# The order of steps in the first attention: K nearer to Q, spreads, values and the next input a unit earlier, the turn of the weights a unit later

## The chip, the cores and the metric

The kernel runs on one core of a Trainium2 chip. The metric is the device time of one execution in microseconds (us); 1603.97 us is the median of three runs before the change.

## What is computed

Four layers follow one another on x of 8 x 512 x 128: a causal attention, a small feed-forward layer with a time shift, a second attention with position slopes, and a mixture of eight experts. Each adds the normalised result to x. The change touches the first attention alone, which takes only the diagonal of the softmax: each token is weighted by its own probability.

```python
Q = jnp.einsum('bmd,hdk->bhmk', x, P_q)
K = jnp.einsum('bmd,hdk->bhmk', x, P_k)
V = jnp.einsum('bmd,hdv->bhmv', x, P_v)
logits = jnp.einsum('bhmk,bhnk->bhmn', Q, K) * math.sqrt(D_K)
logits = jnp.where(causal[None, None], logits, -jnp.inf)
key_weights = jax.nn.softmax(logits, axis=-1)
o = jnp.einsum('bhmm,bhmv->bhmv', key_weights, V)
y = jnp.einsum('bhmv,hdv->bmd', o, P_o)
...
x = x + _layernorm(_L0_attn_ref(_layernorm(x, axis=-1), L0_attn_P_q, L0_attn_P_k, L0_attn_P_v, L0_attn_P_o), axis=-1)
```

There are 8 batches of 512 tokens, 16 heads of 64 columns.

## The kernel before

Each engine has its own list of instructions, written by hand, and waits on semaphores. The first attention goes in turns, one per batch (turns 0 to 7) and two more that finish the last batches (8 and 9). A turn has 32 units: 8 pairs of heads times 4 tiles of 128 query rows. Unit u is tile u % 4 of pair u // 4; its scores are 128 x 128, 256, 384 or 512 columns wide, by tile, for each of the two heads.

For every unit, TensorE makes the scores (L1384) in one of three score buffers (unit_ps 0, unit_ps 1, score_ps) once VectorE has read the unit three before. VectorE masks them and takes the maximum of each row (the custom instruction of L1057, called a reduction here), ScalarE takes the exponential (L751, two instructions), GpSimd cuts out the diagonal (L632, L637), and at the third unit of a pair VectorE adds up the diagonal of the pair before (L1040, diag).

Between units, further steps are dropped in at places that `plan` fixes by number: `put(u, step, off, n)` says that in the turn of batch b, at unit u, every engine does its part of the step for batch b + off. On TensorE and VectorE the steps come behind the unit's own instructions, on ScalarE ahead of them. Steps of one unit run in the order in which they were put.

- q and k: three matmuls each (L1293 to L1295) make Q or K of the next pair. ScalarE copies Q out (L719, q_all), VectorE copies K (L1019, k_all). Scores of a pair wait for both copies.
- v: the same three matmuls for the values of pair j; ScalarE copies them (L724, vt).
- turn_w: four transposes of the softmax weights of the batch before (L1317), copied by ScalarE (L727, wgt_rows). VectorE makes these weights (wgt_parts, L1075) at the end of a turn.
- spread: one matmul (L1322) that spreads the weights of the last batch over the columns of pair j; VectorE multiplies by the values (L1024, vw).
- yt, turn_y, y_copy: ScalarE copies the projection out of the batch before last (L730), TensorE turns it (L1326), ScalarE copies it (L735).
- post_stats and post_add: VectorE's statistics of that result (L930 to L936) and its sum onto x (L968, L971). pre_stats, pre_norm and turn_x: the same statistics of the next batch, its normalised form xn (L950), its transpose (L1300), which ScalarE and VectorE split into xt_hi (L710) and xt_lo (L959). The next batch's first q and k at unit 30 need xt_lo.

Two PSUM banks hold all of these: proj_ps 0 takes q, k (but pair 0's), turn_w and turn_x, proj_ps 1 takes v, spread, turn_y and the projection out (L1335), which stands at the head of a turn. Before TensorE writes a bank it waits until the step that wrote it last has been read (`wait_read`): after v for the copy vt, after spread for vw, after q for q_all, after k for k_all. TensorE's list is in order, so that wait holds up all scores behind it.

Of the kernel before, what the change touches and what calls it, by code (L numbers as in the profile page):

```python
# [23 lines left out]
NT = T // P  # L24
# [27 lines left out]
def build(nc, a, out):  # L52

    with ExitStack() as ctx:
# [254 lines left out]
        def plan(b, act=False):  # L309

            steps = [[] for _ in range(UNITS)]

            def put(u, step, off, n=0):
                if not isinstance(b, int) or 0 <= b + off < B:
                    steps[u].append((step, off, n))

            put(1, "turn_w", -1)
            put(1, "yt", -2)
            put(2, "turn_y", -2)
            put(3, "y_copy", -2)  # L320
            put(6, "post_stats", -2)
            put(10, "post_add", -2)
            for j in range(PAIRS):
                put(5 + 3 * j + act, "spread", -1, j)

                put(j if isinstance(b, int) and b == 0 else 7 + 3 * j, "v", 0, j)
            for c in range(PAIRS - 1):
                put(NT * c, "q", 0, c + 1)
                put(NT * c + 2, "k", 0, c + 1)
            put(19, "pre_stats", 1)  # L330
            put(21, "pre_norm", 1)
            put(29, "turn_x", 1)
            put(30, "q", 1, 0)
            put(30, "k", 1, 0)
            return steps
# [273 lines left out]
        def _(pool):  # L609
# [315 lines left out]
        def _(dve):  # L925
# [111 lines left out]
            def attention_turn(b):  # L1037
# [716 lines left out]
```

How the kernel before makes its waits and increments, by code:

```python
        @block.sync  # L520
# [23 lines left out]
            sp.dma_start(ones_dist[:], a["ones_dist"]).then_inc(rest_in, 16)  # L544
            sp.dma_start(neg_is_lo[:], a["neg_is_lo"]).then_inc(rest_in, 16)
            sp.dma_start(row_is_lo[:], a["row_is_lo"]).then_inc(rest_in, 16)
            sp.dma_start(wr_raw[:], a["L1_ffn_Wr"]).then_inc(rest_in, 16)
            sp.dma_start(first[:], a["first"]).then_inc(rest_in, 16)
            for g in range(GROUPS):
                for odd in range(2):
                    sp.dma_start(row_raw[:, g, odd::2], a["slot_rows"][:, 2 * g + odd, odd::2]).then_inc(qk_in, 16)
            sp.dma_start(row_raw[:, GROUPS:], a["slot_rows"][:, 2 * GROUPS:]).then_inc(qk_in, 16)
            sp.wait_ge(s["pool_const"], 2)
            for r in (0, 2):
                for i, n in enumerate(("L1_attn_bv", "L1_attn_bo", "L1_ffn_rb")):
                    sp.dma_start(bias_raw[r:r + 1, P * i:P * i + a[n].shape[0]], a[n].rearrange("(o p) -> o p", o=1)).then_inc(bias_in, 16)
# [6 lines left out]
                        for n, part in enumerate("qk"):  # L564
                            w = src(part).rearrange("p (g h d) -> p g h d", g=GROUPS, d=HD)
                            sp.dma_start(dst[:, GROUPS * n + g, :, at], w[:, g]).then_inc(qk_in, 16)
            into_slots(wqk_raw[:], lambda n: a["L1_attn_W" + n])
            sp.wait_ge(qk_in, N_QK)
            for p in (0, 2):
                into_slots(row_raw[p:p + 1], lambda n: a["L1_attn_b" + n].rearrange("(o d) -> o d", o=1))
```

## Time and profile before

| | |
|---|---|
| median of three runs (range) | 1603.97 us (1603.4 to 1607.52) |
| the profiled execution | 1611.14 us, of which the span from first to last instruction is 1609.3 |
| busy share of the span | TensorE 88%, VectorE 66%, ScalarE 54%, GpSimd 35% |
| mean granted clock of TensorE | 0.879 |
| scores of the first attention | from 23 to 527 us of the span |

A busy share is a mean over four layers that are limited in different ways, and matmuls are pipelined, so a busy TensorE need not be one at its best. For a change of order, what tells is which wait ends last at each place. In a timeline row the bracket at the end gives the idle time of that engine ahead of the instruction and what ended it.

### The profile page before, as it was taken

Reading aid. Unit: us, or ns where it says so; the run is one execution under the profiler, and the core shown is the slowest. Engines: PE = TensorE matmul, PEld = TensorE weight load, DVE = VectorE, ACT = ScalarE, POOL = GpSimd, SP = SyncE. Lnnn points to the kernel's source line nnn. Section 1 sums busy time; section 2 is a strip of 40 time slices with the busy share of each in tenths; the row PEclk is TensorE's granted clock in tenths of the full one; section 3 lists DMA queues with packets and bytes.
Section 4 is the critical chain, followed back from the end, with each engine's and each line's share of the span. In section 5 each row is a group of like instructions: output and inputs, shape, how many; then the busy total and the mean of one; then the engine's idle time right before and its main releaser. Section 6 shows DMA issues by size and latency. Waiting matters only on the chain.

```text
span 1609.3 us, 32104 instructions
## 1 busy us (share of the span) xinstructions
PE 1419.0 (88%) x10666; PEld 847.8 (53%) x10666; DVE 1055.5 (66%) x3037; ACT 869.0 (54%) x1995; POOL 563.5 (35%) x738
## 2 busy tenths in 40 slices
PE   5888899989999576899998999899977999999997
PEld 3444444444444254555555555555545777777775
DVE  4886877977878487655656546565426676767665
ACT  5776767767768131254545444454445554555553
POOL 2765655656557142000000000000002465555555
PEclk9999999998999687587878767787678999999999
DMA  7100000000000000000000000000001000000000
GB/s 146 22 4 1 1 1 0 0 0 0 0 0 1 0 20 1 2 3 3 2 3 3 3 3 2 3 3 3 3 2 51 1 7 7 7 0 7 7 7 13
DMA packets 40265, 13.81 MB, mean 9 GB/s; under 512 B 23440, under 2 KB 39836, under 8 KB 40148
## 3 DMA queue, kind: packets, MB, share of 16 engines
q1 hardware_dynamic: 40148, 12.27, 3.4%
q8 instruction: 71, 1.16, 0.3%
q14 instruction: 46, 0.38, 0.1%
HBM read 9.64 MB, written 2.10 MB: 7 GB/s over the span
## 4 chain that ended last, share of the span: by engine, by line
PE 44%; issue 23%; POOL 15%; DVE 13%; ACT 3%; SPq 1%; POOLq 1%; DMA 1%; ACTq 0%; DVEq 0%
POOL act_lo L691 7%; PE proj_ps L1487 6%; POOL on_diag L632 5%; PE proj_ps L1293 5%; PE unit_ps L1530 4%; PE unit_ps L1526 3%; PE proj_ps L1295 3%; PE proj_ps L1294 3%; PE proj_ps L1335 3%; PE unit_ps L1384 2%; DVE negmax L1174 2%; POOL diag_parts L637 2%; PE score_ps L1530 2%; DVE qa L1138 1%; DVE probs L1057 1%
## 5 line engine op out<-in xcount | busy, mean ns | idle before, releaser
L751 ACT ACTIVATE probs<-probs,negmax 128x128 f32<-128x128 f32 (+3 forms) x512 | 282.4, 554 | 74.5 <-DVE negmax L1057 74.2
L632 POOL TENSOR_TENSOR on_diag<-probs,ident 128x256 f32<-128x256 f32 x256 | 188.9, 738 | 173.8 <-ACT probs L751 172.0
L1174 DVE TENSOR_REDUCE negmax<-unit_ps 128x2 f32<-128x768 f32 (+3 forms) x160 | 132.3, 848 | 140.6 <-PE unit_ps L1530 140.6
L691 POOL TENSOR_TENSOR act_lo<-act_s,act_hi 128x512 fp32r<-128x512 f32 x128 | 164.1, 1289 | 143.8 <-ACT act_hi L886 143.5
L853 ACT ACTIVATE pt<-unit_ps 128x256 f32<-128x256 f32 (+1 forms) x192 | 114.4, 632 | 138.0 <-PE unit_ps L1530 135.3
L1057 DVE CUSTOM_DVE_ANT_0 probs<-unit_ps,mask_row 128x128 f32<-128x128 f32 (+3 forms) x352 | 154.3, 485 | 35.0 <-PE unit_ps L1384 30.1
L1384 PE MATMUL unit_ps<-k_all,q_all 64*128 64x128 f32 (+3 forms) x704 | 140.3, 492 | 18.7 <-DVE k_all L1019 12.1
L615 POOL TENSOR_TENSOR prstd<-pvar,power 128x4 f32<-128x4 f32 x32 | 32.3, 1009 | 334.5 <-DVE pvar L936 334.5
L1526 PE MATMUL unit_ps<-sub_bf 32*128 32x96 bf16 (+3 forms) x2816 | 116.3, 221 | 36.4 <-DVE qa L1138 26.4
L1246 DVE TENSOR_TENSOR act_f<-silu,unit_ps 128x512 f32<-128x512 f32 x144 | 97.4, 685 | 72.1 <-ACT silu L902 67.4
L902 ACT ACTIVATE silu<-unit_ps 128x512 f32<-128x512 f32 x144 | 85.2, 597 | 108.7 <-PE unit_ps L1295 100.6
L615 POOL TENSOR_TENSOR rstd<-var,power 128x4 f32<-128x4 f32 x32 | 32.9, 1028 | 315.6 <-DVE var L936 315.0
L1526 PEld LDWEIGHTS unit_ps<-sub_bf 32*128 32x128 bf16 x2816 | 82.5, 107 | 109.2 <-issue 59.3
L1174 DVE TENSOR_REDUCE negmax<-score_ps 128x2 f32<-128x256 f32 (+2 forms) x96 | 71.8, 776 | 86.9 <-PE score_ps L1530 86.9
L637 POOL TENSOR_TENSOR diag_parts<-on_diag 128x128 f32<-128x128 f32 x256 | 117.4, 459 | 22.9 <-POOL on_diag L632 5.6
L1487 PE MATMUL proj_ps<-pt,va 128*32 128x512 f32 (+3 forms) x1024 | 122.7, 587 | 2.6 <-DVE ao L1149 2.6
L1293 PE MATMUL unit_ps<-xt_hi,e_hi 128*128 128x512 f32 x288 | 116.1, 403 | 1.5 <-DVE wr_lo L1210 1.5
L1293 PE MATMUL proj_ps<-xt_hi,w_hi 128*128 128x512 f32 x192 | 96.1, 501 | 23.0 <-DVE xt_lo L959 12.1
L1295 PE MATMUL unit_ps<-xt_hi,e_lo 128*128 128x512 f32 x288 | 113.7, 395 | 0.0
L1294 PE MATMUL unit_ps<-xt_lo,e_hi 128*128 128x512 f32 x288 | 113.5, 394 | 0.0
L1384 PEld LDWEIGHTS unit_ps<-k_all,q_all 64*128 64x128 f32 x704 | 57.3, 192 | 87.1 <-issue 55.5
L886 ACT CAST act_hi<-act_s 128x512 fp32r<-128x512 f32 x128 | 78.5, 618 | 42.9 <-DVE act_s L1253 41.0
(227 smaller groups left out, 3215.1 us busy)
## 6 DMA issues: line engine op xcount, KB each, us to landing
x<-in_L_attn_x SPq DMA_DIRECT2D x8, 256.0 KB, 4.5
out<-x SPq DMA_DIRECT2D x8, 256.0 KB, 2.3
qa<-negmax_rows SPq DMA_DIRECT2D x64, 8.0 KB
w_raw<-in_L_attn_P_q SPq DMA_DIRECT2D x1, 512.0 KB, 5.0
w_raw<-in_L_attn_P_k SPq DMA_DIRECT2D x1, 512.0 KB, 6.9
w_raw<-in_L_attn_P_v SPq DMA_DIRECT2D x1, 512.0 KB, 7.5
po_raw<-in_L_attn_P_o SPq DMA_DIRECT2D x1, 512.0 KB, 4.3
e_raw<-in_L_ffn_Wg SPq DMA_DIRECT2D x4, 128.0 KB, 2.3
```

The source lines that it names most:

```text
L632: nc.gpsimd.tensor_tensor(on_diag[:, u % 2], probs[:, u % NP, :, P * t:P * (t + 1)], ident[:].unsqueeze(1).broadcast_to([P, 2, P]), ALU.mu ...
L637: nc.gpsimd.tensor_tensor(diag_parts[:, c % 2, t], on_diag[:, u % 2, :, 0:P // 2], on_diag[:, u % 2, :, P // 2:P], ALU.add).then_inc(s["di ...
L691: nc.gpsimd.tensor_tensor(act_lo[:, n % NA, i], (act_s if n else act_f)[:, i], act_hi[:, n % NA, i].bitcast(F32), ALU.subtract).then_inc(s ...
L751: nc.scalar.activation(probs[:, u % NP, i, 0:w], probs[:, u % NP, i, 0:w], ACT.Exp, bias=negmax[:, t, 2 * c + i:2 * c + i + 1], scale=-1.0 ...
L1057: v.tensor_tensor_reduce(probs[:, u % NP, i, 0:w], score_units[u % NU][:, i, 0:w], mask_row[:, T - w:T], -1.0, BEYOND, ALU.add, ALU.min, n ...
L1174: v.tensor_reduce(negmax[:, t, GH * g + 2 * pair:GH * g + 2 * pair + 2], fill_ps(2 * (SLOTS * g + u))[:, :, at:at + P * (t + 1)], AX_X, AL ...
L1293: mm(dst, lhs[0], rhs[0], start=start, stop=False, skip_group_check=True)
L1294: mm(dst, lhs[0], rhs[1], start=False, stop=False, skip_group_check=True)
L1295: return mm(dst, lhs[1], rhs[0], start=False, stop=stop, skip_group_check=True)
L1384: ins = mm(score_units[u % NU][:, i, 0:w], q_all[rows, c % 2, P * t:w], k_all[rows, c % 2, 0:w], start=True, stop=True, skip_group_check=True)
L1487: ins = mm(proj_ps[1][SLOT * i:SLOT * (i + 1), P * j:T], va[:, j, GH * g + i], pt[:, g % 2, i, j, P * j:T], start=j == 0, stop=j == NT - 1 ...
L1526: mm(unit[:, i, mask_at + cols.start:mask_at + cols.stop], sub_bf[rows, 0, part], sub_bf[rows, mask, part, cols], start=start and r == 0, ...
```

## The change

Six numbers of the plan change. K of the next pair moves from the third unit of a pair to the second, straight behind Q. Spread j moves from unit 5 + 3j to 4 + 3j, values j from unit 7 + 3j to 6 + 3j (in turn 0 values stay at unit j). turn_x moves from unit 29 to 28, turn_w from unit 1 to 2. Nothing is added or taken out, and every engine's list has as many instructions as before.

```diff
-            put(1, "turn_w", -1)
             put(1, "yt", -2)
+            put(2, "turn_w", -1)
             put(2, "turn_y", -2)
...
-                put(5 + 3 * j + act, "spread", -1, j)
-
-                put(j if isinstance(b, int) and b == 0 else 7 + 3 * j, "v", 0, j)
+                put(4 + 3 * j + act, "spread", -1, j)
+
+                put(j if isinstance(b, int) and b == 0 else 6 + 3 * j, "v", 0, j)
...
-                put(NT * c + 2, "k", 0, c + 1)
+                put(NT * c + 1, "k", 0, c + 1)
...
-            put(29, "turn_x", 1)
+            put(28, "turn_x", 1)
```

On TensorE, units 9 to 12 of a turn before: L1384 are the scores of units 9, 10, 11 and 12, the two groups of L1293 to L1295 are values 1 and K of pair 3, L1322 is spread 2.

```order
L1384 MATMUL unit_ps<-k_all,q_all 128x256 x2
L1384 MATMUL unit_ps<-k_all,q_all 128x384 x2
L1293 MATMUL proj_ps<-xt_hi,w_hi 128x512
L1294 MATMUL proj_ps<-xt_lo,w_hi 128x512
L1295 MATMUL proj_ps<-xt_hi,w_lo 128x512
L1293 MATMUL proj_ps<-xt_hi,w_hi 128x512
L1294 MATMUL proj_ps<-xt_lo,w_hi 128x512
L1295 MATMUL proj_ps<-xt_hi,w_lo 128x512
L1384 MATMUL score_ps<-k_all,q_all 128x512 x2
L1322 MATMUL proj_ps<-wgt_rows,pair_rows_r 128x512
L1384 MATMUL unit_ps<-k_all,q_all 128x128 x2
```

The same units after, where the last row is the first matmul of values 2:

```order
L1384 MATMUL unit_ps<-k_all,q_all 128x256 x2
L1293 MATMUL proj_ps<-xt_hi,w_hi 128x512
L1294 MATMUL proj_ps<-xt_lo,w_hi 128x512
L1295 MATMUL proj_ps<-xt_hi,w_lo 128x512
L1293 MATMUL proj_ps<-xt_hi,w_hi 128x512
L1294 MATMUL proj_ps<-xt_lo,w_hi 128x512
L1295 MATMUL proj_ps<-xt_hi,w_lo 128x512
L1384 MATMUL unit_ps<-k_all,q_all 128x384 x2
L1322 MATMUL proj_ps<-wgt_rows,pair_rows_r 128x512
L1384 MATMUL score_ps<-k_all,q_all 128x512 x2
L1384 MATMUL unit_ps<-k_all,q_all 128x128 x2
L1293 MATMUL proj_ps<-xt_hi,w_hi 128x512
```

Values 1 and K now stand ahead of unit 10's scores, spread 2 ahead of unit 11's, and values 2 right behind unit 12's.

On VectorE, from post_add (L968, L971) at unit 10 to vw 2 (L1024) before; L1057 are unit 11's two reductions with the reading of their results:

```order
L968 TENSOR_SCALAR delta<-y_tokens,pmv,prstd 128x128 x4
L971 TENSOR_TENSOR x<-x,delta 128x512
L1019 COPY k_all<-proj_ps 128x512
L1040 TENSOR_REDUCE diag<-diag_parts 128x4x2
L1057 ISA probs,negmax<-score_ps,mask_row 128x512
L1057 ISA negmax 128x1
L1057 ISA probs,negmax<-score_ps,mask_row 128x512
L1057 ISA negmax 128x1
L1024 TENSOR_TENSOR vw<-vt,proj_ps 128x512
```

And after, from the copy of K at unit 9 on:

```order
L1019 COPY k_all<-proj_ps 128x512
L1057 ISA probs,negmax<-unit_ps,mask_row 128x384
L1057 ISA negmax 128x1
L1057 ISA probs,negmax<-unit_ps,mask_row 128x384
L1057 ISA negmax 128x1
L968 TENSOR_SCALAR delta<-y_tokens,pmv,prstd 128x128 x4
L971 TENSOR_TENSOR x<-x,delta 128x512
L1024 TENSOR_TENSOR vw<-vt,proj_ps 128x512
L1040 TENSOR_REDUCE diag<-diag_parts 128x4x2
```

K's copy has moved ahead of unit 10's reductions and of post_add; vw 2 has moved from behind unit 11's reductions to directly behind post_add.

## Rows read from the trace of the kernel before

**Rows 1.** Busy time by stretch, one row per turn, turns 2 to 6.

```profile
core 0: us, PE busy (x) PEld busy (x) DVE busy (x) ACT busy (x) POOL busy (x), PEclk, DMA share, GB/s
145.70:211.60 65.90, 59.72 (x238) 28.62 (x238) 50.86 (x186) 46.23 (x148) 39.92 (x66) 0.95 0.00 1
211.60:274.90 63.30, 56.69 (x237) 27.31 (x236) 50.87 (x186) 46.01 (x148) 39.90 (x66) 1.00 0.00 0
274.90:339.40 64.50, 58.19 (x237) 28.00 (x236) 50.86 (x186) 46.12 (x148) 39.88 (x66) 0.97 0.00 0
339.40:406.20 66.80, 60.94 (x239) 29.46 (x238) 50.89 (x186) 46.31 (x148) 39.90 (x66) 0.92 0.00 0
406.20:471.10 64.90, 58.26 (x239) 27.96 (x238) 50.97 (x186) 46.01 (x148) 39.90 (x66) 0.97 0.00 0
```

**Rows 2.** Groups by line, 0 to 700 us: busy, mean ns, idle before and releasers.

```profile
L1384 PE MATMUL unit_ps<-k_all,q_all 64*128 64x128 f32 (+3 forms) x704 | 140.3, 492 | 18.7 <-DVE k_all L1019 12.1 <-issue 6.0 <-DVE negmax L1057 0.5
...
L1293 PE MATMUL proj_ps<-xt_hi,w_hi 128*128 128x512 f32 x192 | 96.1, 501 | 23.0 <-DVE xt_lo L959 12.1 <-DVE w_lo L1086 7.0 <-DVE vw L1024 2.1
```

**Rows 3.** Timeline of TensorE in turn 4: start us, us, instruction [idle before <-releaser].

```profile
287.86 0.49 PE L1384 MATMUL score_ps<-k_all,q_all 64*128 64x128 f32 x4 [0.50 <-DVE k_all L1019]
...
289.60 1.35 PE L1384 MATMUL unit_ps<-k_all,q_all 64*128 64x256 f32 x8
...
292.47 1.13 PE L1384 MATMUL score_ps<-k_all,q_all 64*128 64x512 f32 x4
293.53 0.50 PE L1322 MATMUL proj_ps<-wgt_rows,pair_rows_r 32*128 32x512 f32 x1
295.71 0.49 PE L1384 MATMUL unit_ps<-k_all,q_all 64*128 64x128 f32 x4 [1.68 <-DVE k_all L1019]
...
317.97 0.49 PE L1384 MATMUL unit_ps<-k_all,q_all 64*128 64x128 f32 x4 [0.73 <-DVE k_all L1019]
...
329.71 0.47 PE L1293 MATMUL proj_ps<-xt_hi,w_hi 128*128 128x512 f32 x1 [1.65 <-DVE xt_lo L959]
```

**Rows 4.** Timeline of VectorE, units 10 and 11 of turn 4.

```profile
291.06 0.55 DVE L1057 CUSTOM_DVE_ANT_0 probs<-unit_ps,mask_row 128x384 f32<-128x384 f32 x1
...
292.01 1.86 DVE L968 TENSOR_SCALAR delta<-y_tokens,pmv,prstd 128x128 f32<-128x128 f32 x4
...
294.79 0.68 DVE L1019 COPY k_all<-proj_ps 128x512 f32<-128x512 f32 x1
295.39 0.67 DVE L1040 TENSOR_REDUCE diag<-diag_parts 128x8 f32<-128x512 f32 x1
295.99 0.68 DVE L1057 CUSTOM_DVE_ANT_0 probs<-score_ps,mask_row 128x512 f32<-128x512 f32 x1
...
297.20 0.68 DVE L1024 TENSOR_TENSOR vw<-vt,proj_ps 128x512 f32<-128x512 f32 x1
```

**Rows 5.** Timeline of ScalarE, unit 11 of turn 4 and the Q copy behind it.

```profile
296.70 0.72 ACT L751 ACTIVATE probs<-probs,negmax 128x512 f32<-128x512 f32 x1 [2.42 <-DVE negmax L1057]
...
298.13 0.56 ACT L719 COPY q_all<-proj_ps 128x512 f32<-128x512 f32 x1
```

**Rows 6.** Timeline of VectorE, turn 4: pre_stats, what follows it, and pre_norm.

```profile
311.31 0.87 DVE L930 BATCH_NORM_STATS2 st<-x 128x6 f32<-128x128 f32 x4
...
312.75 0.29 DVE L1057 CUSTOM_DVE_ANT_0 probs<-score_ps,mask_row 128x128 f32<-128x128 f32 x1
...
314.47 1.71 DVE L950 TENSOR_SCALAR xn<-x,mv,rstd 128x128 f32<-128x128 f32 x4
```

**Rows 7.** Timeline, turns 0, 1 and 8: Q copies of ScalarE, waits of TensorE.

```profile
47.99 0.56 ACT L719 COPY q_all<-proj_ps 128x512 f32<-128x512 f32 x1
...
52.96 0.56 ACT L719 COPY q_all<-proj_ps 128x512 f32<-128x512 f32 x1
...
63.77 0.49 PE L1384 MATMUL unit_ps<-k_all,q_all 64*128 64x128 f32 x4 [3.20 <-issue]
...
84.52 0.74 PE L1317 MATMUL proj_ps<-ident,wgt_parts 128*32 128x128 f32 x4 [3.59 <-DVE wgt_parts L1075]
...
530.80 0.66 PE L1326 MATMUL proj_ps<-ident,yt 128*128 128x128 f32 x4 [1.14 <-ACT yt L730]
```

## Prediction, made before the changed kernel ran

> **What bounds the kernel now.** I read the busy shares by turn first, then which waits of TensorE recur, then three queues side by side over one turn. In the first attention a turn (one batch, 32 units) takes 63.3 us where the granted clock stays at 1.00, and TensorE is busy for 56.7 us of it against 50.9 on VectorE and 46.0 on ScalarE [rows 1]. TensorE works through its list in order, so a turn is TensorE's work plus its gaps, and the gaps are 6.6 us. Some two thirds of them have two causes [rows 2]: scores that wait for the copy of K (12.1 us in all on the tile unit_ps alone), and the next turn's Q that waits for xt_lo (12.1 us, once in each of seven turns). Rows 3 show them in one turn: 1.68 us ahead of unit 12, 0.73 ahead of unit 24, 1.65 ahead of the next Q; a further 0.50 stands ahead of unit 8. Rows 4 say why unit 12 waits: K of pair 3 is copied at 294.79, behind post_add, which runs from 292.01 to 294.79. Turns in which the clock falls are longer: 65.9, 64.5, 66.8 and 64.9 us at 0.95, 0.97, 0.92 and 0.97 [rows 1], 8.9 us in all over 63.3.
>
> **The change part by part.** No instruction is added or removed, and no DMA moves; every term is a wait that goes or comes. I walked one steady turn through the three queues with the durations of rows 3 to 6, from the first score to the projection out.
>
> *K one unit earlier.* K's copy now precedes post_stats (unit 6), post_add (unit 10) and pre_norm (unit 21 to 22), so the waits of 0.5, 1.68 and 0.73 go: 2.9 us a turn. But on TensorE the three K matmuls (0.8 to 0.9 us, half of the 1.55 below and an overlap) now stand ahead of the score of the third unit of each pair, and VectorE gets that score later. At unit 10 this is V and K together, some 1.55 us (290.95, the end of the scores of units 9 and 10, to 292.47) [rows 3]. At present units 9 and 10 are scored back to back and VectorE starts post_add early; that head start is what is given up.
>
> *Spread and values one unit earlier.* Spread 2 moves from unit 11 to unit 10, where VectorE does post_add first; values 2 move from unit 13 to 12, and they write the PSUM bank that spread 2 occupies until VectorE has made vw. From the end of unit 10's score VectorE needs its reduction 0.95 (291.06 to 292.01), post_add 2.78 (to 294.79) and vw 0.68: 4.4 us [rows 4]. TensorE in that time has spread 0.50, the score of unit 11 1.06 and of unit 12 about 0.45 [rows 3]: 2.0 us. So values 2 wait **2.4 us**, and Q of pair 4 and all later scores are queued behind them. Then spread 3 waits for ScalarE to copy values 2, which stands behind the exponentials of unit 11, and those behind post_add as well: after vw VectorE does diag 0.60 and its first reduction, the exponential starts 0.71 after that began, two take 1.43, the copy 0.56 [rows 4, 5]; less the 0.08 by which vw's end overlaps, 3.2 us, against 2.2 of TensorE work (two projections 1.55, one score 0.6). Another **1.0 us**. Where before 1.68 was lost, 3.4 is lost.
>
> The same shape returns at units 19 to 25. From the score of unit 19 on, VectorE has its reduction 1.21, vw 0.60, pre_stats 1.44, reductions of 0.43 and 0.69 (my estimate by width from 0.95 and 1.21), K's copy 0.60, pre_norm 1.65 (1.71 with its overlap), a reduction 0.95 and vw 0.68, together 8.25 [rows 4, 6]. TensorE has two spreads, five scores of 0.42 to 1.06 (0.21 per 128 columns, from the 1.06), and Q, V and K, about 7.0. Values 6 wait **1.3 us**, and spread 7 behind ScalarE's copy of them **1.0 us**. At unit 9 values 1 wait for vw 1: from unit 6's score on, VectorE has 0.95, post_stats (as pre_stats, 1.44), diag 0.60, unit 7's 1.21 and vw 0.68, or 4.9, against values 0, Q, a spread and three scores, 4.3: **0.6**. At unit 4 spread 0 waits for ScalarE's y_copy, which it no longer trails by a unit: from turn_w's end copies of 0.56 and 0.56 with unit 2's two exponentials between them (1.2, by width from 1.43), against turn_y 0.4 and the scores of units 3 and 4: **0.45**.
>
> *The input turned one unit earlier.* ScalarE's xt_hi now stands ahead of unit 28's exponentials instead of behind them, but ScalarE is later by the slip above: from VectorE's first reduction of unit 27 on, 0.71, 1.43, copy 0.56, xt_lo 0.68 and some 0.3 of hand-overs, 3.7, against 2.8 for the rest of values 7, the turn and three scores. Of the 1.65 wait [rows 3] about **0.9** stays.
>
> *Sum of a steady turn.* New waits 2.4 + 1.0 + 1.3 + 1.0 + 0.6 + 0.45 + 0.9 = 7.65; gone 2.9 + 1.65 = 4.55; net 3.1, and the many short waits of 0.2 to 0.3, for V's copy above all, come out 0.4 lower in the walk. I take **+2.7 us** a turn. Six turns (2 to 7) have it: **+16.2**. From below, the walk could be off by half of the two later stalls (1.2 us); from above, by the 0.4 just taken off and 0.6 of further slip: 1.5 to 3.7 a turn, 9 to 22.
>
> *The first turn.* From pair 3 on ScalarE sets its pace, 4.97 us from one Q copy to the next (47.99 to 52.96) [rows 7]. K must wait for that copy, and now the third score follows K. The loop becomes wait 0.15, K 0.9, score 0.92, reduction 0.95, diag 0.60, start of the exponential 0.71, two of them 1.43, copy 0.56: 6.2. That is 1.2 for each of three pairs, 3.6 us; K 6 now goes ahead of pre_norm, so the wait of 3.20 at unit 24 [rows 7] largely goes, but pre_norm still delays unit 22's reduction. I take **+2.7** (bounds 0 and +3.7).
>
> *The weights turned one unit later.* In turn 1 the turn of the weights waits 3.59 us for VectorE [rows 7]; K 1 (0.9) and unit 2's score (0.84) now run in that wait: **−1.7**. In turns 2 to 7 the projection out at the head of the turn covers the weights either way: nothing, and were that cover gone the wait of turn 1 would come back. In the last turns yt is copied ahead of wgt_rows, which can take up to 1.1 us off one wait [rows 7]: −0.5. Turn 1 has no post_stats and no post_add; its gains and stalls balance in the walk.
>
> *The clock.* The four falls above cost 1.2 to 3.5 us each [rows 1]. They came in four of the five turns of rows 1, though the waits are alike in all five, so a turn's waits alone don't say where the clock falls. I take no change; bounds: all falls gone, −8.9, or 3.5 in each of six turns, +12. The Trainium skill, "TensorE: Matmul & The Clock Gate", section "A second HAM failure mode: psum-queue depth-cycling", has it that short idles between groups of matmuls, as banks are cycled, make the clock go back and forth and cost throughput. The trace agrees for four turns and not for the one with 6.6 us of gaps at 1.00 [rows 1]; by the rule the sum would be 12 us higher, by that turn it stays.
>
> **Sum.** 16.2 + 2.7 − 1.7 − 0.5 = +16.7 us. The profiled execution took 1611.1 us (span 1609.3 and 1.8 around it), 7.2 above the median of 1604.0, and would become 1627.8; the median 1620.7.
>
> **The rivals.**
> (A) Faster. The removed waits are gone and nothing takes their place, because VectorE, busy 50.9 of 63.3 us [rows 1], absorbs its lateness. Then six turns gain 4.55 each: 27 us, 1577. It decides if values 2 don't wait for vw 2, that is if post_add (2.78) were over before TensorE has done three short steps (2.0). Against it stand the rows: post_add can't begin before unit 10's score, which now comes after V and K. The Trainium skill, "Perfetto Trace Analysis", section "Optimization Strategy", advises to find the gaps of the engine that limits, see what each waits for, and let that start sooner. The trace agrees that the gaps end with K's copy; by that rule alone the time is that of this rival.
> (B) No change. The slip at units 12 and 13 is half of what I find (1.2), and with fewer short waits the clock's falls go too: 6 × 1.5 + 0.5 = +9.5, less 8.9, 1604.5.
> (C) More than forecast. Each steady turn falls to the lower clock after unit 12: 16.7 + 12 = +29, 1633. For it: longer waits than now, close together; against it: a wait that comes while the clock is low absorbs part of it.
>
> **How the numbers follow.** Forecast 0.66, with its own range of 1612 to 1628; A 0.12, B 0.10, C 0.12. The range is 1604 to 1638: below B's time, above the steady turn's upper bound (22) with the same 0.5 of the other terms and the clock's upper bound (12), which is 34.5 over the median. It leaves out A, and little else. Within 0.3% (4.8 us) is about what can be told from no change. Faster by more 0.13, within 0.10, slower by more 0.77.
>
> **What would show it.** In the changed profile the waits of scores for K's copy should be nearly gone from the grouped rows, and waits of the projection matmuls for vw should have grown from 2.1 us [rows 2] to above 20, with some 2.5 us at unit 12 directly after post_add. Spreads waiting for ScalarE's vt copy should reach about 2 us a turn. The wait for xt_lo should fall from 1.65 to about 0.9. A clean turn should take about 66 us, and in the first turn Q copies should be 6.2 us apart. If unit 12's projection starts without a wait, the forecast fails at its main term, and A holds.

## Result and profile after

| | before | after |
|---|---|---|
| median of six runs each, side by side (range) | 1606.29 us (1603.4 to 1607.52) | 1627.62 us (1614.93 to 1631.72) |
| ratio, 95% interval | | 1.0115 [1.0081, 1.015] |
| span of the profiled execution | 1609.3 us | 1625.5 us |
| mean granted clock of TensorE | 0.879 | 0.876 |
| turn 2 begins (projection out, L1335) | 138.1 us | 139.4 us |
| turns 2 to 7 | 383.5 us | 395.9 us |
| from there to the end of the first attention | 42.5 us | 39.5 us |
| the rest, with the same code in both | 1045.2 us | 1050.8 us |

The changed kernel is slower, by 0.8 to 1.5%. The ratios here and below leave out the few runs that were far slower than the others of the same kernel (the slowest, of the run after_split, took 2308 us). The end of the first attention is taken here as the first transpose of the next layer's input, the feed-forward's (L1430): 564.1 us before, 574.7 after. So of the 16.2 us between the two spans 10.6 lie in the first attention and 5.6 behind it.

The rows that answer to [rows 2], groups by line of the kernel after:

```profile
L1384 PE MATMUL unit_ps<-k_all,q_all 64*128 64x128 f32 (+3 forms) x704 | 141.1, 484 | 1.3 <-DVE negmax L1057 1.3
...
L1293 PE MATMUL proj_ps<-xt_hi,w_hi 128*128 128x512 f32 x192 | 96.5, 502 | 54.7 <-DVE vw L1024 29.6 <-ACT q_all L719 8.3 <-DVE xt_lo L959 8.3
...
L1322 PE MATMUL proj_ps<-wgt_rows,pair_rows_r 32*128 32x512 f32 x64 | 34.1, 532 | 23.8 <-ACT vt L724 11.6 <-DVE vw L1024 7.8 <-ACT y_tokens L735 4.4
```

The waits of scores for k_all are gone: 18.7 us of idle time ahead of L1384 on unit_ps have become 1.3. The idle time ahead of the projections (L1293) has gone from 23.0 to 54.7, and 29.6 of it ends with VectorE's vw, which released 2.1 before. Spreads (L1322) wait 11.6 for ScalarE's copy vt.

TensorE in turn 4, which answers to [rows 3]; start and length in us, at the end the idle time ahead and its releaser:

```profile
285.65 0.50 PE L1322 MATMUL proj_ps<-wgt_rows,pair_rows_r 32*128 32x512 f32 x1 [0.62 <-ACT y_tokens L735]
...
294.56 0.50 PE L1293 MATMUL proj_ps<-xt_hi,w_hi 128*128 128x512 f32 x1 [0.61 <-DVE vw L1024]
...
296.26 0.92 PE L1384 MATMUL unit_ps<-k_all,q_all 64*128 64x384 f32 x4
...
298.50 0.39 PE L1384 MATMUL unit_ps<-k_all,q_all 64*128 64x128 f32 x4
301.67 0.50 PE L1293 MATMUL proj_ps<-xt_hi,w_hi 128*128 128x512 f32 x1 [2.78 <-DVE vw L1024]
...
302.65 0.63 PE L1293 MATMUL proj_ps<-xt_hi,w_hi 128*128 128x512 f32 x1
303.08 0.63 PE L1294 MATMUL proj_ps<-xt_lo,w_hi 128*128 128x512 f32 x1
...
310.23 0.50 PE L1322 MATMUL proj_ps<-wgt_rows,pair_rows_r 32*128 32x512 f32 x1 [0.41 <-ACT vt L724]
...
324.46 0.50 PE L1293 MATMUL proj_ps<-xt_hi,w_hi 128*128 128x512 f32 x1 [1.50 <-DVE vw L1024]
...
327.68 0.50 PE L1322 MATMUL proj_ps<-wgt_rows,pair_rows_r 32*128 32x512 f32 x1 [0.92 <-ACT vt L724]
...
335.18 0.47 PE L1293 MATMUL proj_ps<-xt_hi,w_hi 128*128 128x512 f32 x1 [1.17 <-DVE xt_lo L959]
```

In order: spread 0 behind y_copy, values 1 behind vw 1, the scores of unit 10 and of unit 12, values 2 behind vw 2 with 2.78 us of idle time, two further matmuls, spread 4, values 6, spread 7, and Q of the next batch behind xt_lo. The two rows behind values 2 take 0.63 us for 128x512 where the same step takes 0.39 to 0.50 elsewhere: TensorE has fallen to the lower clock there (granted 0.50 from 302.3 to 305.6 us, that is 1.2 of 2.4 GHz). Such a stretch is called a fall here.

VectorE beside it, from the copy of K at unit 9 on, which answers to [rows 4]:

```profile
296.37 0.69 DVE L1019 COPY k_all<-proj_ps 128x512 f32<-128x512 f32 x1 [0.76 <-PE proj_ps L1295]
297.23 0.56 DVE L1057 CUSTOM_DVE_ANT_0 probs<-unit_ps,mask_row 128x384 f32<-128x384 f32 x1 [0.16 <-PE unit_ps L1384]
...
298.19 1.83 DVE L968 TENSOR_SCALAR delta<-y_tokens,pmv,prstd 128x128 f32<-128x128 f32 x4
300.05 0.96 DVE L971 TENSOR_TENSOR x<-x,delta 128x512 f32<-128x512 f32 x1
300.94 0.67 DVE L1024 TENSOR_TENSOR vw<-vt,proj_ps 128x512 f32<-128x512 f32 x1
```

K is copied at 296.37, ahead of post_add, and nobody waits for it. But unit 10's scores, alone behind V and K instead of at the tail of two units scored in a row, run from 296.26 to 297.2, post_add runs from 298.19 to 300.94, and vw 2, which values 2 need, only from there to 301.6. TensorE starts values 2 at 301.67.

Busy time by turn, turns 3 to 7, columns as in [rows 1]:

```profile
212.60:278.70 66.10, 57.47 (x237) 28.70 (x236) 51.41 (x186) 46.52 (x148) 39.61 (x66) 0.97 0.00 0
278.70:344.90 66.20, 57.59 (x239) 28.47 (x238) 51.49 (x186) 46.49 (x148) 39.65 (x66) 0.97 0.00 0
344.90:413.80 68.90, 60.29 (x237) 29.61 (x236) 51.77 (x186) 46.62 (x148) 39.62 (x66) 0.93 0.00 0
413.80:480.00 66.20, 57.59 (x239) 28.60 (x238) 51.42 (x186) 46.53 (x148) 39.63 (x66) 0.97 0.00 0
480.00:542.30 62.30, 56.57 (x227) 27.45 (x226) 47.36 (x169) 45.25 (x146) 38.52 (x65) 0.95 0.00 1
```

Three of turns 3 to 6 take 66.1 to 66.2 us at 0.97, one 68.9 at 0.93; turn 7, with less work, takes 62.3 at 0.95 against 57.6 before. VectorE is busy for 51.4 us of a turn, against 50.9 in [rows 1].

### The profile page after: what moved, and what is told of

Read it like the earlier page. It is cut to its first block, busy times and chain, and to the rows that moved or that the text cites. A ratio compares the mean times of both kernels' runs of the same rounds, so it can differ in the third digit from the quotient of the medians.

```text
span 1625.5 us, 32104 instructions
## 1 busy us (share of the span) xinstructions
PE 1420.3 (87%) x10666; PEld 853.5 (53%) x10666; DVE 1059.7 (65%) x3037; ACT 871.5 (54%) x1995; POOL 562.1 (35%) x738
## 4 chain that ended last, share of the span: by engine, by line
PE 43%; issue 25%; POOL 14%; DVE 11%; ACT 3%; SPq 1%; POOLq 1%; DMA 1%; ACTq 0%; DVEq 0%
POOL act_lo L691 7%; PE proj_ps L1487 7%; POOL on_diag L632 5%; PE proj_ps L1293 5%; PE unit_ps L1530 4%; PE unit_ps L1526 4%; PE proj_ps L1335 3%; PE proj_ps L1295 3%; PE proj_ps L1294 3%; DVE negmax L1174 2%; PE score_ps L1530 2%; POOL diag_parts L637 2%; ACT probs L751 2%; PE score_ps L1526 2%; DVE qa L1138 1%
## 5 line engine op out<-in xcount | busy, mean ns | idle before, releaser
L1057 DVE CUSTOM_DVE_ANT_0 probs<-unit_ps,mask_row 128x128 f32<-128x128 f32 (+3 forms) x352 | 156.0, 486 | 49.5 <-PE unit_ps L1384 44.2
L1526 PE MATMUL unit_ps<-sub_bf 32*128 32x96 bf16 (+3 forms) x2816 | 117.1, 224 | 33.6 <-DVE qa L1138 26.9
L1246 DVE TENSOR_TENSOR act_f<-silu,unit_ps 128x512 f32<-128x512 f32 x144 | 97.4, 685 | 72.2 <-ACT silu L902 67.4
L1293 PE MATMUL proj_ps<-xt_hi,w_hi 128*128 128x512 f32 x192 | 96.5, 502 | 54.7 <-DVE vw L1024 29.6
L1526 PEld LDWEIGHTS unit_ps<-sub_bf 32*128 32x128 bf16 x2816 | 83.4, 108 | 114.0 <-issue 58.6
L1384 PE MATMUL unit_ps<-k_all,q_all 64*128 64x128 f32 (+3 forms) x704 | 141.1, 484 | 1.3 <-DVE negmax L1057 1.3
L1487 PE MATMUL proj_ps<-pt,va 128*32 128x512 f32 (+3 forms) x1024 | 127.6, 606 | 2.6 <-DVE ao L1149 2.6
L1293 PE MATMUL unit_ps<-xt_hi,e_hi 128*128 128x512 f32 x288 | 116.1, 403 | 1.5 <-DVE wr_lo L1210 1.5
L1295 PE MATMUL unit_ps<-xt_hi,e_lo 128*128 128x512 f32 x288 | 113.7, 395 | 0.0
L1293 PEld LDWEIGHTS proj_ps<-xt_hi,w_hi 128*128 128x128 f32 x192 | 37.5, 195 | 114.6 <-DVE vw L1024 37.5
```

The lines of the kernel that those rows point to most:

```text
L1057: v.tensor_tensor_reduce(probs[:, u % NP, i, 0:w], score_units[u % NU][:, i, 0:w], mask_row[:, T - w:T], -1.0, BEYOND, ALU.add, ALU.min, n ...
L1293: mm(dst, lhs[0], rhs[0], start=start, stop=False, skip_group_check=True)
L1295: return mm(dst, lhs[1], rhs[0], start=False, stop=stop, skip_group_check=True)
L1384: ins = mm(score_units[u % NU][:, i, 0:w], q_all[rows, c % 2, P * t:w], k_all[rows, c % 2, 0:w], start=True, stop=True, skip_group_check=True)
L1487: ins = mm(proj_ps[1][SLOT * i:SLOT * (i + 1), P * j:T], va[:, j, GH * g + i], pt[:, g % 2, i, j, P * j:T], start=j == 0, stop=j == NT - 1 ...
L1526: mm(unit[:, i, mask_at + cols.start:mask_at + cols.stop], sub_bf[rows, 0, part], sub_bf[rows, mask, part, cols], start=start and r == 0, ...
```

## Experiments

Three theories went on record. **M**: VectorE's long steps, post_add above all, stand between a score that now comes late and the vw that frees the bank. **K**: the copies of Q and K on other engines hold the third score of a pair, wherever VectorE's steps stand. **C**: the clock. All ratios are to the kernel before on the same chip, with a 95% interval. A turn is measured here from one projection out (L1335) to the next.

| run | ratio | a steady turn, us at clock | end of first attention | the rest |
|---|---|---|---|---|
| before, first and second profile | 1 | 63.3 at 1.00 to 66.8 at 0.92; 64.9 at 0.97 | 564.1; 559.5 | 1045.2; 1038.4 |
| after, first and second profile | 1.0115 [1.0081, 1.015] | 66.1 at 0.97 to 69.0 at 0.93 | 574.7; 574.5 | 1050.8; 1050.9 |
| k_only | 1.0223 [1.0176, 1.027] | 66.0 at 1.00 to 70.5 at 0.92 | 586.8 | 1047.7 |
| sv_only | 1.0205 [1.0157, 1.0253] | 67.4 to 71.7 | 595.8 | 1045.1 |
| k_sv | 1.0219 [1.0179, 1.0259] | 69.3 to 72.0 | 601.9 | 1045.0 |
| after_tw1 | 1.0146 [1.0103, 1.0189] | 66.9 at 0.97 to 69.0 | 588.3 | 1035.2 |
| after_pa11 | 1.0036 [1.0009, 1.0062] | 63.5 at 1.00 to 64.0 at 0.97 | 556.4 | 1051.8 |
| after_pa11_pn23 | 0.9985 [0.9957, 1.0014] | 62.7 at 1.00 to 65.5 at 0.95 | 554.7 | 1054.5 |
| before_pa12 | 1.0048 [1.0026, 1.0071] | 64.9 at 0.97 | 560.3 | 1050.8 |
| tx_only | 0.9966 [0.9937, 0.9995] | 62.6 at 1.00, 63.8 at 0.97 | 552.9 | 1044.9 |
| after_split | 0.9944 [0.9917, 0.997] | 62.8 at 1.00 | 548.6 | 1042.0 |
| split | 0.981 [0.9776, 0.9843] | 59.8 at 1.00 | 526.7 | 1048.7 |

### K alone, and spreads and values alone

The kernel before with one part of the change each. k_only:

```diff
-                put(NT * c + 2, "k", 0, c + 1)
+                put(NT * c + 1, "k", 0, c + 1)
```

> Only K is moved, from the third unit of a pair to the second; all else as before. Theory M (VectorE's long steps, post_add above all, stand between a score that now comes late and the vw that frees the bank): the waits of scores for K's copy (0.50, 1.68, 0.73 us a turn) go, but unit 10's score comes later, so post_add does, and values 2 at unit 13 wait about 2.1 us for vw 2; a turn at the full clock is about 65 us against 63.3, the kernel about 10 us slower than before, ratio 1.006. Rival K (the whole loss is that K waits for ScalarE's copy of Q and holds up the third score, wherever VectorE's steps stand): all of the loss of the full change is here, ratio 1.0115. Rival C (the clock is what costs): turns at the full clock stay at 63.3.

sv_only:

```diff
-                put(5 + 3 * j + act, "spread", -1, j)
+                put(4 + 3 * j + act, "spread", -1, j)
-                put(j if isinstance(b, int) and b == 0 else 7 + 3 * j, "v", 0, j)
+                put(j if isinstance(b, int) and b == 0 else 6 + 3 * j, "v", 0, j)
```

> Only spread and values are moved one unit earlier; all else as before. Theory M: unit 10's score stays early, so values 2 hardly wait; but vw 2 now stands directly behind post_add and ahead of K's copy, so the score of unit 12 waits about 2.5 us for K's copy in place of 1.68; a turn at the full clock is about 64.5, ratio 1.004. Rival K: K is where it was, so the time is that of before, within 0.3%. Rival C: turns at the full clock stay at 63.3.

Both missed by size, under every theory: each part alone costs more than the whole change. Timeline of TensorE in k_only, one turn:

```profile
290.18 0.50 PE L1293 MATMUL proj_ps<-xt_hi,w_hi 128*128 128x512 f32 x1 [0.67 <-ACT wgt_rows L727]
...
304.02 0.70 PE L1293 MATMUL proj_ps<-xt_hi,w_hi 128*128 128x512 f32 x1 [1.23 <-ACT q_all L719]
...
312.47 0.50 PE L1293 MATMUL proj_ps<-xt_hi,w_hi 128*128 128x512 f32 x1 [0.76 <-DVE vw L1024]
...
334.55 0.54 PE L1293 MATMUL proj_ps<-xt_hi,w_hi 128*128 128x512 f32 x1 [1.39 <-DVE vw L1024]
...
345.65 0.77 PE L1293 MATMUL proj_ps<-xt_hi,w_hi 128*128 128x512 f32 x1 [2.26 <-DVE xt_lo L959]
```

And in sv_only:

```profile
306.29 0.49 PE L1384 MATMUL unit_ps<-k_all,q_all 64*128 64x128 f32 x4 [3.04 <-DVE k_all L1019]
...
330.02 0.49 PE L1384 MATMUL unit_ps<-k_all,q_all 64*128 64x128 f32 x4 [1.61 <-DVE k_all L1019]
```

With K alone the scores' waits for k_all go, but K 1 waits for the copy of the turned weights, another K for ScalarE's copy of Q (1.23), values for vw (0.76 and 1.39, where M had 2.1 for the first), and xt_lo comes 2.26 late instead of 1.65. With spreads and values alone the wait of unit 12 for k_all grows from 1.68 to 3.04, since vw 2 now runs ahead of K's copy as well, behind post_add. The waits tell the turn that stays at the full clock: in k_only's one such turn they sum to 9.1 us, against 6.6 in the one of before, and it takes 66.0 us against 63.3. They don't tell its other turns, which take 67.0 to 70.5 with falls.

### The two together, without the moves of turn_x and turn_w

```diff
-            put(2, "turn_w", -1)
+            put(1, "turn_w", -1)
             put(1, "yt", -2)
...
-            put(28, "turn_x", 1)
+            put(29, "turn_x", 1)
```

> The changed kernel with turn_x back at unit 29 and turn_w back at unit 1, so K, spreads and values alone. The K move alone measured 1.0223 and the spreads and values alone 1.0205. If the two simply add, this reads about 1.043 (1675 us). If they repair each other (a late K wait behind post_add goes when K is copied ahead of it, as the changed kernel's trace shows no k_all waits), it reads the changed kernel's 1.0115 plus what the two last numbers bring: K at unit 1 again waits for ScalarE's wgt_rows copy (0.67 us in the K-only trace), and the wait for xt_lo is again 1.9 to 2.3 instead of 1.17: about 1.6 us in each of six turns, 10 us, so 1636 us, ratio 1.018. A ratio over 1.03 speaks for simple addition, under 1.025 for repair.

Measured 1.0219: the parts don't add, as repair says, but it is 0.4% above what was worked out. after_tw1 puts only turn_w back:

> The changed kernel with turn_w alone back at unit 1. Changed kernel 1.0115, the same with turn_w and turn_x both back 1.0219. In that run K at unit 1 waits for wgt_rows, 0.67 us a turn, and xt_lo waits some 0.8 longer a turn. If the waits alone set the time, turn_w brings back 0.67 x 7 = 4.7 us: 1.0145. If turn_w is what made most of the 17 us between the two (spread 0 and y_copy behind it start elsewhere, or the clock falls more often), 1.018 to 1.022; if it is turn_x, 1.0115 to 1.014.

1.0146 is the value of the waits alone, but the profile says otherwise: the first attention ends 13.6 us later than in after, and the rest is 15.6 shorter. Of the 13.6, 4.8 come before turn 2 and 2.5 behind turn 7, which the waits of six turns don't contain:

```profile
87.26 1.01 PE L1317 MATMUL proj_ps<-ident,wgt_parts 128*32 128x128 f32 x4 [3.58 <-DVE wgt_parts L1075]
88.94 0.80 PE L1293 MATMUL proj_ps<-xt_hi,w_hi 128*128 128x512 f32 x1 [0.66 <-ACT wgt_rows L727]
```

This is turn 1. With turn_w at unit 1 its transposes wait 3.58 us (2.71 in after), K 1 waits 0.66 more for wgt_rows, and TensorE runs at the lower clock there, 128x512 in 0.80. So by this one profile turn_w's move is worth more in the first attention than its waits; in the profiled execution the short rest hides that. How the timed 1.0% of turn_w and turn_x divides between the two is therefore not settled.

### post_add one unit later in the changed kernel

```diff
-            put(10, "post_add", -2)
+            put(11, "post_add", -2)
```

> The whole change, and post_add moved from unit 10 to unit 11, that is behind vw 2. Theory M: the wait of 2.78 us of values 2 at unit 12 goes to nothing (vw 2 is over 1.6 us after unit 10's score, TensorE needs 2.0 to come to values 2); the later waits of 1.50 and 0.93 stay; a turn falls from 66.1 to about 63.2, the kernel by 17 us, to the time of before within 0.4%. Rival K: K and the scores stand as in the change, ratio 1.0115 as there. Rival C: no change of the turns at the full clock.

TensorE in turn 4 of this run:

```profile
297.45 0.50 PE L1322 MATMUL proj_ps<-wgt_rows,pair_rows_r 32*128 32x512 f32 x1 [0.93 <-ACT vt L724]
...
302.92 0.50 PE L1322 MATMUL proj_ps<-wgt_rows,pair_rows_r 32*128 32x512 f32 x1 [1.01 <-ACT vt L724]
...
317.15 0.50 PE L1293 MATMUL proj_ps<-xt_hi,w_hi 128*128 128x512 f32 x1 [1.50 <-DVE vw L1024]
```

The wait of 2.78 is gone, spreads 3 and 4 wait for vt (0.93 and 1.01) and values 6 still for vw (1.50). The turn falls by 2.6 us to 63.5, the first attention ends 18 us earlier, and the ratio comes from 1.0115 to 1.0036. That is what theory M expects in the place it named; K's 1.0115 is outside the interval. Moving pre_norm as well (21 to 23) was to take the 1.50:

> As the run with post_add at unit 11, and pre_norm moved from unit 21 to unit 23, that is behind vw 6. Theory M: the wait of 1.50 us of values 6 goes too, and with it most of the 0.93 of spread 7; a turn of about 61.3 us; the kernel at about 1593 us, ratio to before 0.991. Rival K: ratio 1.0115 as the change. Rival C: no change of the turns at the full clock.

It did, but 0.89 of the 0.93 ahead of spread 7 stayed, and the ratio is 0.9985, not 0.991: the one turn at the full clock takes 62.7 us, two others, at 0.95, take 65.5, longer than any turn of after_pa11. Here theory C has its case.

### The same single move in the kernel before

```diff
-            put(10, "post_add", -2)
+            put(12, "post_add", -2)
```

> The kernel before with one number changed: post_add from unit 10 to unit 12, behind K's copy of unit 10 and behind the reductions of unit 12. Theory M: the k_all wait of 1.68 us in each of seven turns goes, and post_add stands where no bank is read until vw 3 at unit 14: 1.68 x 7 = 12 us less, bounds 5 to 14 (part may turn into a wait for a score buffer at units 15 and 16), ratio 0.993. Rival K: K holds the third score wherever post_add stands, ratio 1.000.

A miss, with the sign wrong. TensorE in one turn:

```profile
287.86 0.49 PE L1384 MATMUL score_ps<-k_all,q_all 64*128 64x128 f32 x4 [0.50 <-DVE k_all L1019]
...
302.36 0.49 PE L1384 MATMUL unit_ps<-k_all,q_all 64*128 64x128 f32 x4 [2.13 <-DVE k_all L1019]
```

The wait for k_all has not gone. It has moved from unit 12 (1.68) to unit 16 (2.13), because the whole block of post_add, here from 296.01 to 299.28, and the steps queued behind it now stand ahead of the next copy of K (301.45). The turn is 64.9 us, the same as in the second profile of before, and the first attention ends 0.8 later than there. So a block on VectorE that is moved whole finds the next copy to hold up. By these profiles, what makes the run 0.5% slower does not lie in the first attention; the section on the unexpected returns to it.

### turn_x alone

```diff
-            put(29, "turn_x", 1)
+            put(28, "turn_x", 1)
```

> The kernel before with one number changed: turn_x from unit 29 to 28. The wait for xt_lo ahead of the next batch's first Q (1.65 us in turn 4 before, 1.17 in the changed kernel) should go down by 0.5 to 0.9 us in seven turns: 3.5 to 6 us, 1600 us, ratio 0.997, all else as before. The theory of VectorE's long steps and the rival of the K waits both say this; the theory that the clock takes back what a shorter wait gives says 1.000.

0.9966, as expected, by another way: the wait for xt_lo falls by 0.4 (to 1.24), but turns take 62.6 us at 1.00 and 63.8 at 0.97 in alternation, where the second profile of before has 64.9 at 0.97 throughout. Beside that profile most of the gain of turns 2 to 6, 9.1 us, is a fall of the clock that no longer comes in each turn (turn 7, with a long fall of its own, takes 61.1 instead of 57.6 and gives part of it back):

```profile
325.82 0.70 PE L1293 MATMUL proj_ps<-xt_hi,w_hi 128*128 128x512 f32 x1 [1.66 <-DVE xt_lo L959]
326.32 0.63 PE L1294 MATMUL proj_ps<-xt_lo,w_hi 128*128 128x512 f32 x1
```

These are Q and its second matmul in before's second profile, 1.66 us late and then at 0.63 instead of 0.39. In tx_only the same Q comes behind a wait of 1.24 and takes 0.47. A wait shorter by 0.4 and no fall behind it came together here in a single profile; that the one brought the other is not shown.

### VectorE's long steps cut up

The kernel before with post_add's four normalisations and its sum as steps of their own (post_delta, post_res), pre_norm in four (pre_xn):

```diff
-            put(6, "post_stats", -2)
-            put(10, "post_add", -2)
+            put(7, "post_stats", -2)
+            for t, u in enumerate((12, 13, 15, 16)):
+                put(u, "post_delta", -2, t)
...
+            put(17, "post_res", -2)
             put(19, "pre_stats", 1)
-            put(21, "pre_norm", 1)
-            put(29, "turn_x", 1)
+            for t, u in enumerate((21, 22, 23, 25)):
+                put(u, "pre_xn", 1, t)
+            put(28, "turn_x", 1)
...
+                elif step == "post_delta":
+                    if n == 0:
+                        dve.wait_ge(s["pn_rstd"], level("pn_rstd", 0, b, 1))
+                    v.tensor_scalar(delta[:, n], y_tokens[:, n], pmv[:, n, 0:1], prstd[:, n:n + 1],
+                                    ALU.subtract, ALU.mult).then_inc(s["pn_delta"], 1)
```

> The kernel before with VectorE's long steps cut up and spread out: post_stats from unit 6 to 7, post_add's four normalisations at units 12, 13, 15 and 16 and its sum onto x at unit 17, pre_norm's four parts at units 21, 22, 23 and 25, turn_x at unit 28; K, spreads and values stay where they were before. Theory M (VectorE's long steps, post_add above all, stand between a step and the read that frees its bank): the waits for k_all of 0.50 and 1.68, for vw of 0.73 and part of the one for xt_lo go, a turn at the full clock comes from 63.3 to 59.6 to 60.4 us, the time to about 1580, ratio 0.985. Rival K (K waits for ScalarE's copy of Q or holds up the third score wherever VectorE's steps stand): the k_all waits stay, ratio 0.997 from turn_x alone. Rival C (the clock takes back what is freed, as it did in the run with pre_norm moved): the waits go, turns at 2.4 GHz are short, but more stretches fall to a lower granted clock, ratio 0.993 to 1.000.

0.981 [0.9776, 0.9843]: faster than both kernels, 1577.9 us in the median. The turn of 59.8 us is theory M's, and the time is a little under its 0.985; C's 0.993 and K's 0.997 did not hold. The move of turn_x is part of this run and gave 0.9966 alone, so some 1.6% are left for the cutting and the new places of the pieces, which no run separates. Busy time of one stretch as long as a turn, then the longest waits of one turn of TensorE (line numbers are 12 higher in this kernel):

```profile
311.00:371.00 60.00, 56.49 (x237) 27.66 (x238) 50.15 (x188) 46.39 (x150) 39.83 (x66) 1.00 0.00 0
```

```profile
343.41 0.49 PE L1396 MATMUL unit_ps<-k_all,q_all 64*128 64x128 f32 x4 [0.31 <-DVE k_all L1022]
...
346.44 0.49 PE L1334 MATMUL proj_ps<-wgt_rows,pair_rows_r 32*128 32x512 f32 x1 [0.32 <-ACT vt L727]
...
368.06 0.47 PE L1305 MATMUL proj_ps<-xt_hi,w_hi 128*128 128x512 f32 x1 [1.24 <-DVE xt_lo L962]
```

VectorE is busy for 50.1 us of these 60, hardly less than the 50.9 of [rows 1]; only where its work stands has changed. The wait for k_all at unit 16 is 0.31, and every steady turn is at 1.00.

The same cut was then put into the changed order, with the pieces at units that this order leaves free (post_delta 11, 12, 14, 15, post_res 18, pre_xn 21, 23, 24, 26):

> The changed kernel's order of K, spreads, values, turn_w and turn_x with VectorE's long steps cut up as in the run split, but at units that this order leaves free: post_stats at 7, post_add's four normalisations at 11, 12, 14 and 15, its sum onto x at 18, pre_norm's four parts at 21, 23, 24 and 26. Theory M (what cost time in the changed kernel is VectorE's long steps between a step and its vw): the waits of 2.78 for v 2 and 1.50 for v 5 go, what stays is the wait for vt at spreads 3 and 7 (0.93 each) and for xt_lo (1.2), a turn 61 to 62.5 us, the time within 1% of split's, 0.981 to 0.99. Rival K (the order of the change has a cost of its own, whatever VectorE does): the time stays at or over the 1.0036 of the run with post_add at unit 11.

0.9944 lies between the two theories. Turns take 62.8 us at 1.00, 3.0 more than split's. Two rows of VectorE, post_stats at unit 7 and vw 1, and then the waits of TensorE:

```profile
283.71 0.87 DVE L933 BATCH_NORM_STATS2 pst<-y_tokens 128x6 f32<-128x128 f32 x4
...
285.10 0.68 DVE L1027 TENSOR_TENSOR vw<-vt,proj_ps 128x512 f32<-128x512 f32 x1
```

```profile
276.52 0.50 PE L1334 MATMUL proj_ps<-wgt_rows,pair_rows_r 32*128 32x512 f32 x1 [0.62 <-ACT y_tokens L738]
...
285.84 0.50 PE L1305 MATMUL proj_ps<-xt_hi,w_hi 128*128 128x512 f32 x1 [1.03 <-DVE vw L1027]
...
293.32 0.50 PE L1334 MATMUL proj_ps<-wgt_rows,pair_rows_r 32*128 32x512 f32 x1 [0.92 <-ACT vt L727]
...
314.70 0.50 PE L1334 MATMUL proj_ps<-wgt_rows,pair_rows_r 32*128 32x512 f32 x1 [0.94 <-ACT vt L727]
```

The waits of 2.78 and 1.50 for vw are gone, as M says. Spread 0 behind y_copy, values 1 behind vw 1, and spreads 3 and 7 behind vt have 0.62, 1.03, 0.92 and 0.94. The waits of at least 0.2 in this turn sum to 5.9 us, those of a turn of split to 3.3. Of this difference the 1.03 is still theory M's: vw 1 starts at 285.10, as soon as post_stats is over, which was not cut and in this order stands directly ahead of it. What is left, some 1.6 us a turn, lies for the most part with ScalarE's copies, y_copy and vt. So the changed order seems to have a cost of its own, but a smaller one than the 3 us. Why the copies vt come later in it is open: a spread and the values copied ahead of it stand one unit apart in both orders.

### Second profiles of both kernels

> The changed kernel once more, for a second profile. If the places in its first profile are typical, the first attention ends near 575 us of the span again, with waits of about 2.8 us for vw 2 and 1.5 for vw 5 in every turn, and the span is 1620 to 1630; if the part behind the first attention, whose code is the same, differs by more than 3 us from the first profile's 1051, then that part varies by itself and the timed difference can't be put on places to better than that.

> The kernel before once more, for a second profile: first attention ends at 564 us of the span and the rest takes 1045 if its first profile is typical (the changed kernel's second profile gave 574.5 and 1050.9 beside 574.7 and 1050.8 in its first). If so, 10.5 us of the difference lie in the first attention and 5.7 behind it. If this profile ends the first attention under 560, or the rest takes 1050, the places differ from run to run.

The changed kernel repeats to 0.2 us (574.5 and 1050.9). The kernel before does not: 559.5 and 1038.4, with steady turns of 64.9 at 0.97, each with the fall shown under turn_x alone. The first attention of after is thus 10.4 to 15.2 us longer by these profiles, and the rest 5.6 to 12.5.

## Why the prediction was right in its sum and where it missed

The time of 1621 against a ratio of 1.0115, which is 1622 on the median of 1604, agrees within the interval. The sum is made of other parts than predicted, and that it comes so near is in part luck: by the first profiles the first attention, for which +16.7 was forecast, gives 10.6, and 5.6 come from code that the sum left out.

**K's waits go: as predicted.** No score waits for k_all in the changed kernel.

**The new waits of a steady turn: as predicted.** In the order of the prediction's sum, forecast and turn 4 of after: values 2, 2.4 and 2.78; spread 3, 1.0 and none; values 6, 1.3 and 1.50; spread 7, 1.0 and 0.92; values 1, 0.6 and 0.61; spread 0, 0.45 and 0.62; xt_lo, 0.9 and 1.17. Forecast 7.65, measured 7.60; a wait of 0.41 ahead of spread 4 is not in the forecast. Spread 3's wait is the one that is missing in that turn, and the clock took it. In turns 2 and 4 the clock falls behind values 2, and spread 3 doesn't wait; in turns 3 and 6 spread 3 waits 0.93, the clock falls behind values 6, and spread 7 doesn't wait. Turn 3:

```profile
235.54 0.50 PE L1293 MATMUL proj_ps<-xt_hi,w_hi 128*128 128x512 f32 x1 [2.78 <-DVE vw L1024]
...
238.76 0.49 PE L1322 MATMUL proj_ps<-wgt_rows,pair_rows_r 32*128 32x512 f32 x1 [0.93 <-ACT vt L724]
...
257.85 0.79 PE L1293 MATMUL proj_ps<-xt_hi,w_hi 128*128 128x512 f32 x1 [1.50 <-DVE vw L1024]
258.44 0.63 PE L1294 MATMUL proj_ps<-xt_lo,w_hi 128*128 128x512 f32 x1
```

The slower matmuls run for the most part in time that TensorE would have waited, so such a fall costs little: from values 2 to spread 4 it is 8.56 us in turn 4, with the fall, and 8.10 in turn 3; from values 6 to the next Q 11.19 in turn 3, with the fall, and 10.72 in turn 4. Rival A fell with the 2.78, and B's 1604.5, which is no change, lies outside the interval. C's 1633 does too: the falls behind unit 12 came in turns 2, 4 and 5 and not in each, and the argument that the prediction held against C, that a wait at the low clock absorbs part of a fall, is what turns 2 and 4 show. The run after_pa11 shows the cause of the 2.78: with post_add behind vw 2 the wait is gone.

**The net of a turn, +2.7: the step that failed is "The clock. ... I take no change".** Most turns of after take 66.1 to 66.2 us with one short fall in each. Less the 0.46 that such a fall costs, a turn without one would take some 65.7 (an estimate from turns 3 and 4; none was profiled), 2.4 over the 63.3 of before and near the forecast. But the clock did change. In before's second profile each of turns 2 to 6 has a fall behind the wait for xt_lo and takes 64.9; in the first, four of five have falls. Over 63.3 a turn that is 7.9 and 9.4 us. In after, four short falls and a long one in turn 5 (behind values 2 again, 10.2 us long, 69.0 us for the turn) cost 5.1 over 65.7. Turn 7, at 0.95, takes 4.7 more than before. Turns 2 to 7 together cost 12.4 us (first profiles: 395.9 - 383.5) or 14.0 (second profile of before: 381.9), not 16.2.

**A term was missing.** The sum had nothing for the code behind the first attention, since nothing is changed there. It takes 5.6 to 12.5 us longer by these profiles; the last section says where.

**The first turn and turn_w: near the forecast by place, not by cause.** By place, the copy of Q at the first unit of turn 1 comes 2.6 us later in after (83.65 against 81.02), and turn 1 from there on takes 1.4 less, where +2.7 and -1.7 were forecast (4.4 later and 0.4 less by before's second profile). The parts are others. Q copies come 6.2, 7.1, 6.2 and 7.8 us apart, where 6.2 was forecast for three pairs:

```profile
42.90 0.50 PE L1293 MATMUL proj_ps<-xt_hi,w_hi 128*128 128x512 f32 x1 [0.61 <-ACT q_all L719]
...
49.08 0.50 PE L1293 MATMUL proj_ps<-xt_hi,w_hi 128*128 128x512 f32 x1 [1.76 <-ACT q_all L719]
...
88.78 0.61 PE L1317 MATMUL proj_ps<-ident,wgt_parts 128*32 128x128 f32 x4 [2.71 <-DVE k_all L1019]
```

These are K's projections of two pairs, each behind ScalarE's q_all, and the turn of the weights in turn 1. The loop of 6.2 is there, but slower passes and a fifth wait (70.20, 1.70 us) are added, and the clock is at 0.74 from 62 to 75 us (0.87 in after's second profile), against 0.85 and 1.00 in before's profiles. By after_tw1 turn 2 would begin at 144.2 without the move of turn_w, 6.1 later than in before's first profile, instead of the forecast 2.7: more than half of that comes in turn 1, whose gains and stalls the prediction let balance. The move of turn_w gives 4.8 back, instead of 1.7. The sum to turn 2, +1.0 forecast, is +1.3 by the first profiles and +4.0 by before's second.

**The tail: -0.5 forecast, -3.0 measured** (42.5 to 39.5; -2.7 by before's second profile). The wait of 1.14 for yt [rows 7] is gone whole, and the last projections out take 8.7 us at the clock they get instead of 10.1. Both are turn_w's: with it back at unit 1, after_tw1 has the 1.14 again, 9.8 for those projections, and a tail of 42.0.

**Where the clock falls.** Falls come behind waits here: behind values 2 (2.78) and values 6 (1.50) in after, behind unit 12's wait for k_all (1.68) and behind xt_lo (1.66) in before, in none of split's steady turns, whose longest wait is 1.24. Not each such wait brings one: turn 3 of before has 1.68 and 1.65 and stays at 1.00. The Trainium skill, "TensorE: Matmul & The Clock Gate", section "A second HAM failure mode: psum-queue depth-cycling", says that short idles between groups of matmuls make the clock go back and forth and cost throughput. The traces agree that it goes back and forth behind waits. How much that costs, though, went by what stands behind the fall: after waits longer than before and has the same 0.97 in most turns, and the extra 12 us of the forecast's other sum did not come in the first attention.

**A gap's cause that starts sooner.** K's copy came sooner, and the gap moved to the next bank, because on VectorE a step of 2.8 us stayed whole in front of something TensorE needs. The Trainium skill, "Perfetto Trace Analysis", section "Optimization Strategy", advises to let the dependency behind a gap start sooner, or complete faster. The change followed the first way; the second is nearer to what split does.

## What to carry to other kernels

Where an engine with an ordered list has a step that is several times longer than what its partner can run ahead, moving the partner's work only chooses who waits behind that step (before_pa12, k_only and sv_only each show another one). A better place for the step can help, as in after_pa11, where 1.0115 became 1.0036; cutting the step into pieces and spreading them gave, with turn_x a unit earlier, 1.9% here with the same amount of work. Parts of a re-ordering that share buffers do not add: two halves that cost 2% each cost 2% together, so each must be tried with the other. And a time difference of half a per cent can lie in code that is the same in both kernels, so compare the spans of the stages before explaining one.

## What was not expected of the hardware

The second attention has the same instructions in all these kernels, and yet the stretch that begins 130 us behind the end of the first attention runs at one of several clocks. Busy time of 70 us there, in the first profile of before, in after, and in before_pa12, whose first attention ends within 1 us of before's second profile:

```profile
694.10:764.10 70.00, 63.97 (x936) 36.86 (x936) 39.66 (x77) 35.27 (x55) 1.01 (x1) 0.82 0.01 3
```

```profile
704.70:774.70 70.00, 64.23 (x861) 36.99 (x861) 36.47 (x71) 32.90 (x52) 1.01 (x1) 0.72 0.01 3
```

```profile
690.30:760.30 70.00, 64.23 (x861) 36.96 (x858) 36.48 (x71) 32.89 (x52) 1.01 (x1) 0.72 0.01 3
```

The granted clock is 0.82 in one and 0.72 in the others, and 936 matmuls have run against 861. Both profiles of before have 0.82 and both of after 0.72, so in that stretch each kernel repeats its own. From its first to its last score (L1526) the second attention takes 555.7 and 549.0 us in before, 562.0 and 562.1 in after, 561.9 in before_pa12, and what follows it 413.3 to 413.8 in all profiles but two (417.0 in after_pa11, 416.3 in after_pa11_pn23). So most of what the rest differs by lies in the second attention, and there length and mean granted clock go together in all fourteen profiles, from 545.6 us at 0.761 (after_tw1) to 562.5 at 0.729 (after_pa11_pn23). What decides the clock there is open: no run varied it by itself, and it does not follow the length of the first attention (before_pa12 beside before's second profile).

The other surprise is how little a fall of the clock can cost. In after the matmuls behind values 2 take 0.63 instead of 0.39, and the turn is longer by 0.46 us for it, since TensorE would else have waited 0.93 for spread 3's values. In before the same slower matmuls run behind the wait for xt_lo, with the projection out behind them and nothing to wait for, and cost 1.6 us (64.9 against 63.3).
